# A two-layer feature-crossing tower: scratch rows loaded in interleaved order, and six of sixteen layer-two chunks split into rounded and residual parts

**Trace summary.** One profiled execution on the slowest core, in us unless ns is written; L12 is line 12 of the kernel. 1 busy time (PEld: TensorE's weight loads), 2 busy tenths in 40 slices (PEclk: granted clock), 3 DMA queues, 4 the chain that ended last, 5 costly groups with the idle time before them and its releaser, 6 DMA issues.

```text
span 1181.4 us, 13803 instructions
## 1 busy us (share of the span) xinstructions
PE 1139.1 (96%) x2660; PEld 506.7 (43%) x2660; DVE 819.4 (69%) x710; ACT 553.8 (47%) x2251; POOL 129.4 (11%) x165
## 2 busy tenths in 40 slices
PE   1779999999999999999999999999999999999999
PEld 0234444444444444444444444444444444444443
DVE  1658677886666787666778766678866667876660
ACT  0436454445455444545444545544454554445432
POOL 4111111100111110111110011111011111000000
PEclk9889999999999999999999999999999999999999
DMA  7999667877666786766687766678776668876010
GB/s 181 239 215 214 156 159 163 199 170 171 159 155 158 180 197 161 168 157 157 157 196 181 172 157 157 158 169 199 161 176 158 155 158 185 188 165 157 21 36 0
DMA packets 75981, 190.89 MB, mean 162 GB/s; under 512 B 16257, under 2 KB 32129, under 8 KB 75842
## 3 DMA queue, kind: packets, MB, share of 16 engines
q1 hardware_dynamic: 69778, 183.62, 66.6%
q0 software_dynamic: 4096, 4.20, 2.0%
q10 hardware_dynamic: 2096, 2.96, 0.8%
HBM read 174.99 MB, written 15.73 MB: 161 GB/s over the span
## 4 chain that ended last, share of the span: by engine, by line
PE 92%; DMA 3%; SPq 3%; issue 1%; ACT 0%; POOL 0%; DVE 0%; DVEq 0%; ACTq 0%; POOLq 0%
PE acc L490 72%; PE acc L471 17%; DMA embedded<-fetched 2%; SPq L208 2%; PE acc L477 1%; DMA rot<-embedded 1%; SPq L200 1%; PE hid L529 1%; POOL fetched L171 0%; ACT hid L372 0%; DMA fetched<-in_tables,rows_now 0%; DVE plain L309 0%; DMA rows_sb<-in_bases 0%; PE acc L524 0%; PE acc L535 0%
## 5 line engine op out<-in xcount | busy, mean ns | idle before, releaser
L490 PE MATMUL acc<-plain,w_sb 128*128 128x512 f32 x2048 | 890.4, 595 | 8.6 <-DVE plain L309 8.6
L309 DVE TENSOR_TENSOR plain<-hid,rot 128x1024 f32<-128x1024 f32 x512 | 605.5, 1217 | 286.0 <-PE acc L490 282.1
L490 PEld LDWEIGHTS acc<-plain,w_sb 128*128 128x128 f32 x2048 | 390.8, 191 | 490.3 <-issue 479.1
L381 ACT ACTIVATE acc<-acc,b_sb 64x64 f32<-64x64 f32 (+1 forms) x1008 | 290.9, 305 | 200.5 <-PE acc L490 199.6
L372 ACT ACTIVATE hid<-acc,b_sb 32x1024 f32<-32x1024 f32 (+1 forms) x192 | 205.9, 1073 | 337.8 <-DVE plain L309 249.8
L471 PE MATMUL acc<-plain,w_sb 128*128 128x512 f32 x512 | 227.9, 598 | 28.5 <-DVE plain L290 26.8
L381 ACT ACTIVATION_READ_ACCUMULATOR acc<-acc,b_sb (+2 forms) x1008 | 228.1, 226 | 0.4
L290 DVE TENSOR_TENSOR plain<-unrot,rot 128x1024 f32<-128x1024 f32 x128 | 155.3, 1213 | 19.9 <-DMA rot<-embedded 19.7
L471 PEld LDWEIGHTS acc<-plain,w_sb 128*128 128x128 f32 x512 | 97.6, 192 | 153.0 <-issue 147.8
L171 POOL DMA_INDIRECT fetched<-in_tables,rows_now x128 | 122.8, 959 | 57.2 <-issue 31.2
L166 POOL COPY rows_now<-rows_sb 128x4 int32 (+1 forms) x32 | 5.9, 186 | 810.0 <-DMA embedded<-fetched 810.0
(11 more groups left out here) (22 smaller groups left out, 19.7 us busy)
## 6 DMA issues: line engine op xcount, KB each, us to landing
rot<-embedded SPq DMA_DIRECT2D x576, 256.0 KB, 4.9
unrot<-embedded SPq DMA_DIRECT2D x64, 256.0 KB, 3.8
embedded<-fetched SPq DMA_DIRECT2D x64, 128.0 KB, 4.5
embedded<-fetched SPq DMA_DIRECT2D x96, 64.0 KB, 3.6
fetched<-in_tables,rows_now POOLq DMA_INDIRECT x128, 4.2
w_sb<-in_w ACTq DMA_DIRECT2D x1, 1024.0 KB, 5.4
embedded<-fetched SPq DMA_DIRECT2D x32, 32.0 KB, 5.0
rot<-in_wt ACTq DMA_DIRECT2D x1, 512.0 KB, 4.8
```

The costliest lines, as they stand in the source:

```text
L309: nc.vector.tensor_tensor(plain2[:, c % PLAIN2_SLOTS, :], hid[:, arr, :], rot[:, par, j, :], ALU.mult).then_inc(plain2_ready, 1)
L381: done = nc.scalar.activation(acc[rows, at], acc[rows, at], ACT.Relu, bias=bias[rows, :], accum_out=sums[rows, bass.ds(t * SAMPLES + n, 1)])
L490: done = nc.tensor.matmul(acc[:, at], w2_sb[:, c, :], plain2[:, c % PLAIN2_SLOTS, at], start=(c == 0), stop=(c == CHUNKS2 - 1))
```

**Starting point.**

| | before |
|---|---|
| time, median of 3 runs | 1183.59 us (1182.18 to 1184.41) |
| profiled execution: time / span | 1183.22 us / 1181.4 us |
| TensorE matmul busy (PE) | 1139.1 us, 96% |
| VectorE busy (DVE) | 819.4 us, 69% |
| ScalarE busy (ACT) | 553.8 us, 47% |
| GpSimd busy (POOL) | 129.4 us, 11% |
| SyncE's and ScalarE's large transfers (queue q1) | 183.62 MB, 66.6% of 16 DMA engines' span |
| granted TensorE clock | 0.994 of full speed |
| chain that ended last | PE 92%, DMA 3%, SyncE's issuing 3% |

**Computes.**

```python
e = stack([tbl_f[ids[:, f]] for f in range(32)], axis=1)      # 512 x 32 x 64

def cin_layer(h, h0, W, b):
    Wr = W.reshape(W.shape[0], h.shape[1], h0.shape[1])
    return relu(einsum('bhd,bmd,ohm->bod', h, h0, Wr) + b[None, :, None])

x1 = cin_layer(e, e, W1, b1)                                  # 128 outputs
x2 = cin_layer(x1[:, :64], e, W2, b2)                         # 128 outputs
z = sum(concatenate([x1[:, 64:], x2], axis=1), axis=-1)
h = relu(concatenate([z, dense_ctx], axis=1) @ W_top1 + b_top1)
y = relu(h @ W_top2 + b_top2) @ W_top3
```

**Change tried.** Scratch keeps 64 rows for a tile (the 32 fields twice) in place of 120, written by two transfers in place of six. Partition p now holds field p // 4 in its copy p % 4, and each load is one transfer over 128 partitions in place of two over 64. Six chunks of layer two (1, 4, 6, 9, 11, 14) are split: VectorE writes the product to a ring of its own (`product`), ScalarE rounds it to fp32r (`part_hi`), GpSimd subtracts that from the product (`part_lo`), and TensorE runs three fp32r matmuls for each bank in place of one f32 matmul: rounded by rounded weights, residual by rounded weights, rounded by residual weights. The weights of these chunks are split once, before layer two of the first tile. The ring of the other ten chunks has five slots in place of eight; the rings of the parts have four. GpSimd's gathers stand between its subtractions. The weights are laid out to match the new order of the partitions.

```diff
-HALF = P // 2
-SHIFTS = (0, 1, 2, 3, 8, 9, 10, 11)
-
-SEGMENTS = ((0, 24, 8), (8, 0, 32), (40, 0, 32), (72, 16, 16), (88, 0, 16), (104, 0, 16))
-BACK_AT, PLAIN_AT, SHIFTED_AT, HALF_SHIFT = 0, 8, 40, 4
-SCRATCH_ROWS = 120
-MID_BACK = 8
+COPIES = P // FIELDS
+SCRATCH_ROWS = 2 * FIELDS
+MID_SHIFT = FIELDS // 2
...
 PLAIN1_SLOTS = CHUNKS1
-PLAIN2_SLOTS = 8
+SPLIT2 = (1, 4, 6, 9, 11, 14)
+PLAIN2_SLOTS = 5
+PART_SLOTS = 4
+FETCH_AFTER = (0, 1, 3, 4)
...
         plain1 = sb("plain1", [P, PLAIN1_SLOTS, COLS])
         plain2 = sb("plain2", [P, PLAIN2_SLOTS, COLS])
+        product = sb("product", [P, PART_SLOTS, COLS])
+        part_hi = sb("part_hi", [P, PART_SLOTS, COLS], F32R)
+        part_lo = sb("part_lo", [P, PART_SLOTS, COLS], F32R)
         mid_product = sb("mid_product", [P, COLS])
...
-            def step(t, par, turn):
-                rows_of(t + 3, 1 - par, turn)
-                for g in range(GATHERS):
-                    fetch(1 - par, g)
+            def step(t, par, turn, fetching=True):
+
+                if fetching:
+                    rows_of(t + 3, 1 - par, turn)
+                for k in range(S2):
+                    slot = (S2 * par + k) % PART_SLOTS
+                    pool.wait_ge(hi_ready, S2 * t + k + 1)
+                    nc.gpsimd.tensor_tensor(part_lo[:, slot, :], product[:, slot, :], part_hi[:, slot, :].bitcast(F32),
+                                            ALU.subtract).then_inc(lo_ready, 1)
+                    if fetching and k in FETCH_AFTER:
+                        fetch(1 - par, FETCH_AFTER.index(k))
 
             step(0, 0, 1)
             with pool.Fori(0, (TILES - 4) // 2) as i:
                 step(2 * i + 1, 1, i + 2)
                 step(2 * i + 2, 0, i + 2)
+            for t in range(TILES - 3, TILES):
+                step(t, t % 2, None, fetching=False)
...
-                for row, field, n in SEGMENTS:
-                    dst = scratch[bass.ds(t, 1), row:row + n, :]
+                for copy in range(2):
+                    dst = scratch[bass.ds(t, 1), copy * FIELDS:(copy + 1) * FIELDS, :]
                     sp.dma_start(dst.rearrange("o m (s c) -> (o m) s c", s=PER_GATHER),
-                                 fetched[field * PER_GATHER:(field + n) * PER_GATHER, par, :]
-                                 ).then_inc(spread_done[par], 16)
-
-            def halves(out, t, first_row, half_step, loaded):
-
-                for half in range(2):
-                    row = first_row + half * half_step
-                    sp.dma_start(out[half * HALF:(half + 1) * HALF, :],
-                                 scratch[bass.ds(t, 1), row:row + HALF, :].rearrange("o m c -> (o m) c")
-                                 ).then_inc(loaded, 16)
-
-            def shifted(t, par, j, loaded):
-                halves(rot[:, par, j, :], t, SHIFTED_AT + SHIFTS[j], HALF_SHIFT, loaded)
+                                 fetched[:, par, :]).then_inc(spread_done[par], 16)
+
+            def fields_from(t, first, copy_step):
+
+                rows = scratch[bass.ds(t, 1), first:first + FIELDS, :].rearrange("o m c -> (o m) c")
+                return bass.AP(tensor=rows.tensor, offset=rows.offset,
+                               ap=[[COLS, FIELDS], [copy_step * COLS, COPIES], [1, COLS]])
 
...
-                halves(unrot, t, PLAIN_AT, 0, unrot_loaded[par])
+                sp.dma_start(unrot[:], fields_from(t, 0, 0)).then_inc(unrot_loaded[par], 16)
...
-                    shifted(t, par, j, rot_a_loaded[par][j])
+                    sp.dma_start(rot[:, par, j, :], fields_from(t, j, CHUNKS1)).then_inc(rot_a_loaded[par][j], 16)
...
+
+            def split_weights():
+                dve.wait_ge(w2_rounded, S2)
+                for k, c in enumerate(SPLIT2):
+                    done = nc.vector.tensor_tensor(w2_lo[:, k, :], w2_sb[:, c, :], w2_hi[:, k, :].bitcast(F32),
+                                                   ALU.subtract)
+                done.then_inc(w2_ready, 1)
...
-                    dve.wait_ge(plain2_free, N2 * t + c + 1)
-                    nc.vector.tensor_tensor(plain2[:, c % PLAIN2_SLOTS, :], hid[:, arr, :], rot[:, par, j, :],
-                                            ALU.mult).then_inc(plain2_ready, 1)
+                        dve.wait_ge(rot_b_loaded[par], 16 * (ROTS - CHUNKS1) * (turn + 1))
+                    if c in SPLIT2:
+                        k = S2 * par + SPLIT2.index(c)
+                        before = S2 * t + SPLIT2.index(c) + 1 - PART_SLOTS
+                        if not (isinstance(t, int) and before <= 0):
+
+                            dve.wait_ge(lo_ready, before)
+                        out, ready = product[:, k % PART_SLOTS, :], product_ready
+                    else:
+                        dve.wait_ge(plain2_free, N2 * t + plain_before(c) + 1)
+                        out, ready = plain2[:, (N2 * par + plain_before(c)) % PLAIN2_SLOTS, :], plain2_ready
+                    nc.vector.tensor_tensor(out, hid[:, arr, :], rot[:, par, j, :], ALU.mult).then_inc(ready, 1)
...
+            def round2(t, par, k):
+                slot = (S2 * par + k) % PART_SLOTS
+                act.wait_ge(product_ready, S2 * t + k + 1)
+                act.wait_ge(parts_free, S2 * t + k + 1)
+                nc.scalar.activation(part_hi[:, slot, :], product[:, slot, :], ACT.Copy).then_inc(hi_ready, 1)
+
+            def step(t, par, first=False, ahead=2):
 
                 if not first:
                     hidden_rows(t, 1)
                     for piece in range(4):
                         sums1(0, piece)
                     round1(1)
+                round2(t, par, 0)
                 if ahead == 0:
 
...
                 if not first:
                     for piece in range(4):
                         sums2(t - 1, piece)
+                        if piece == 1:
+                            round2(t, par, 1)
+                else:
+                    round2(t, par, 1)
+                round2(t, par, 2)
                 if ahead > 0:
                     hidden_rows(t + 1, 0)
-                    for piece in range(4):
+                round2(t, par, 3)
+                for piece in range(4):
+                    if ahead > 0:
                         sums1(t + 1, piece)
+                    if piece == 1:
+                        round2(t, par, 4)
+                round2(t, par, 5)
                 if ahead > 1:
                     round1(t + 2)
 
             round1(0, first=True)
             hidden_rows(0, 0, fresh=True)
-            step(0, first=True)
+            act.wait_ge(w2_loaded, 32)
+            for k, c in enumerate(SPLIT2):
+                nc.scalar.activation(w2_hi[:, k, :], w2_sb[:, c, :], ACT.Copy).then_inc(w2_rounded, 1)
...
-                    pe.wait_ge(plain2_ready, N2 * t + c + 1)
-                    for at in banks:
-                        done = nc.tensor.matmul(acc[:, at], w2_sb[:, c, :], plain2[:, c % PLAIN2_SLOTS, at],
-                                                start=(c == 0), stop=(c == CHUNKS2 - 1))
-                    done.then_inc(plain2_free, 1)
-
-            pe.wait_ge(w1_ready, 3)
+                    if c in SPLIT2:
+                        k = SPLIT2.index(c)
+                        slot = (S2 * par + k) % PART_SLOTS
+                        pe.wait_ge(lo_ready, S2 * t + k + 1)
+                        for w, parts in ((w2_hi, part_hi), (w2_hi, part_lo), (w2_lo, part_hi)):
+                            for at in banks:
+                                done = nc.tensor.matmul(acc[:, at], w[:, k, :], parts[:, slot, at],
+                                                        start=False, stop=False)
+                        done.then_inc(parts_free, 1)
+                    else:
+                        slot = (N2 * par + plain_before(c)) % PLAIN2_SLOTS
+                        pe.wait_ge(plain2_ready, N2 * t + plain_before(c) + 1)
+                        for at in banks:
+                            done = nc.tensor.matmul(acc[:, at], w2_sb[:, c, :], plain2[:, slot, at],
+                                                    start=(c == 0), stop=(c == CHUNKS2 - 1))
+                        done.then_inc(plain2_free, 1)
+
+            pe.wait_ge(w1_ready, 2)
             layer1(0, first=True)
-            pe.wait_ge(w2_loaded, 32)
+            pe.wait_ge(w2_ready, 1)
             layer2(0, 0, chunks=range(START_CHUNKS))
             layer1(1)
             layer2(0, 0, chunks=range(START_CHUNKS, CHUNKS2))
```

More of the change, by code:

```diff
@@ L43 @@
 TOP_AFTER_CHUNKS = 9
-assert CHUNKS2 % PLAIN2_SLOTS == 0
+assert 2 * (CHUNKS2 - len(SPLIT2)) % PLAIN2_SLOTS == 0 and 2 * len(SPLIT2) % PART_SLOTS == 0
+assert 0 not in SPLIT2 and CHUNKS2 - 1 not in SPLIT2
 def cin_tower(nc, tables, ids, bases, w1a, w1b, w1c, w1d, b1, w2, b2, dense_t, wa, wb, bt1, wt2, bt2, wt3, y):
@@ L69, in cin_tower @@
         unrot = sb("unrot", [P, COLS])
-        rot8 = sb("rot8", [P, COLS])
+        rot16 = sb("rot16", [P, COLS])
```

(62 more changed lines are left out.)

27 lines of the change are left out of this document (14 added, 13 removed).

**Forecast.** The prediction took TensorE to bound the kernel where the change acts. Its terms were 1183.6 - 59 (loop) + 4 (start) = 1128.6 us, given as 1128 us with a range of 1110 to 1158.

**After the run.** Run time went down by 5.0%.

The changed kernel takes 1123.59 us (median of 4 runs, 1123.07 to 1124.73), the kernel before 1183.1 us on the same chip. The ratio is 0.9497, with a 95% interval of 0.9481 to 0.9514: 59.5 us less.

What follows compares the result with a forecast made beforehand.

Steps and rivals of the forecast that it cites:

- The price of the matmuls: Layer two on TensorE: an fp32r matmul takes 0.235 us, an f32 one 0.859; 12 replacements save 1.85 us per tile.
- No starving: Layer two in the loop: the plain ring of five slots holds over 8 us of TensorE's work, so TensorE isn't starved.
- The saving forecast for the loop: Layer two on TensorE: 1.85 us less per tile, all on the path, 59 us over 32 tiles.
- GpSimd's subtraction at 2 to 3 us: Six subtractions per tile on GpSimd: 2 to 3 us each expected, with room for 4.7 us each in a 33 us tile.
- The way to a slower kernel: GpSimd's subtractions take over 5.5 us each, tile 37 us or more, kernel near 1240 us; chance of slower 0.10.
- VectorE gets nothing: Steady tile: the change adds no work to VectorE, while ScalarE gets six roundings, about 6.4 us.
- Half as many load transfers and fewer scratch rows bring little, since loads don't set the pace in the loop: Loads and scratch: the new layout was claimed to bring little, as loads don't set the loop's pace.
- where 2 were counted: Start of the kernel: shorter spreading gains 2 us.
- The start loses 6 us: Start, tile 0: chunk 1's late rounding and subtraction, and splitting the weights before it, lose 6 us.
- the wait for chunk 1: Tile 0, layer two: chunk 1's rounding stands behind one begun at 50.12 us; with the subtraction, TensorE gets it near 55 us.
- The start was forecast 4 us longer: Start of the kernel: 6 us lost and 2 gained by shorter spreading, entered in the sum as plus 4 us.

**Why the prediction was right, and which steps of it missed.**

The forecast was 1128 us with a range of 1110 to 1158; the kernel takes 1123.6 us, and 1183.1 before. The main cause is the one forecast: in six of sixteen chunks of layer two, three fp32r matmuls of 0.231 us replace one f32 matmul of 0.858 us on TensorE, which hardly rests in the loop. The steady tile went from 34.79 to 33.12 us, and with the new loads alone, and no chunk split, it stayed at 34.79 us. That gives 53.6 us over 32 tiles; the start and the end together are about 6 us shorter. In order, the new loads bring 19.7 us (1183.1 to 1163.4) and the split then 39.8 us net (1163.4 to 1123.6). The order matters: with each load cut in two over 64 partitions the split brings 48.8 us (1177.3 to 1128.5).

- **The price of the matmuls, right.** It was read as 0.23 us from the two fp32r matmuls that the kernel already had, and taken as 0.235, for 1.85 us a tile. With GpSimd's subtractions cut to 64 columns the tile was 32.82 us long, which makes it 0.231 us and 1.97 us a tile.
- **"No starving" in the loop, nearly right.** TensorE waits 0.30 us for the residual of chunk 14 in each tile, so 1.67 of the 1.97 us arrive. The saving forecast for the loop was 59 us; 32 tiles at 1.675 us are 53.6.
- **GpSimd's subtraction at 2 to 3 us, right:** 2.37 us undisturbed, 2.5 on average, far from the 4.7 us for which there was room. The way to a slower kernel, with subtractions of 5.5 us and a tile of 37 us or more, didn't come. Its price, near 1240 us, was also added up too low: 32 tiles of 37 us and the 70 us outside the tiles (1183.6 less 32 of 34.8) make 1254 us.
- **"VectorE gets nothing", wrong in its time.** It gets no instruction more in the loop but 4.6 us more in each tile (25.45 to 30.03). Its operations with two inputs in SBUF and GpSimd's subtractions hold each other up: their means went from 1.22 us to 1.50, 2.60 and 3.15, and came back to 1.22 or 1.23 with GpSimd's subtraction cut to 64 columns. The multiply with one input in PSUM kept its 1.21 us. That kernel took 1113.4 us, so the subtraction's length and its collisions together cost about 10 us. By the Trainium skill's page "SBUF — State Buffer", section "Who interferes with whom", a VectorE instruction with two SBUF inputs contends with a GpSimd one that reads SBUF, and one with a single SBUF input does not; the trace agrees with both halves.
- **"Half as many load transfers and fewer scratch rows bring little, since loads don't set the pace in the loop", the step that failed.** It is true of the loop and was carried over to the start, where loads do set the pace: before the change the DMA engines were full (share 1.04 to 1.05) from 20 to 60 us. The new scratch rows and loads alone, with no chunk split, brought 19.7 us, where 2 were counted. With all engines full, between 25 and 35 us, loads over 128 partitions ran at 415 GB/s and ones over 64 partitions at 248. When the loads of the unsplit kernel were cut in two over 64 partitions it took 1177.3 us, so 13.9 of the 19.7 us are the span of partitions; 5.8 are shorter spreading, fewer rows and their order, which no run parts. In the split kernel the same cut cost 4.9 us only (1128.5), as the split has waits of its own at the start. The Trainium skill's page "SBUF — State Buffer", section "Can I just issue two DMAs to hit both halves?", says that only one transfer spanning all 128 partitions reaches all 16 ports; the rates agree: two transfers by columns, each over 128 partitions, kept 395 GB/s, and two by partitions fell to 259.
- **"The start loses 6 us", too small beside the new loads.** Against the kernel with the loads alone, the split delays the middle product of tile 2 by 13.2 us (77.43 to 90.64). That has three parts, of which the third was not in the forecast: layer two began 3.4 us later, about 2.5 of them behind the splitting of the weights; the wait for chunk 1, forecast to end near 55 us, was real (7.4 us, to 49.07 us); and TensorE ran at a granted clock of 0.50 from 35 to 50 us, its lower level of 1.2 GHz, after it had idled, which cost about 4 us. With loads over 64 partitions, as before the change, the split's loss outside the loop is only about 4 us (32 tiles at 1.66 us less the 48.8 us that it brings there), near the 6 forecast: the slow loads hide most of it. But the place of the first rounding in ScalarE's order isn't what it costs: with the first two roundings put forward chunk 1 began 7.4 us earlier, and the time was 1123.5 us. TensorE then waited 3.85 us for the residual of chunk 14 in the same tile, since VectorE's work for tile 2 began no earlier than before, and twice ran into a subtraction.

So the total was nearer than its terms, and that was in part luck. The loop was forecast to give 59 us and gave 53.6. The start was forecast 4 us longer; at tile 2 the kernel was 7.3 us ahead, of which 1.7 belong to layer two of the first tile, so the start was 5.7 us shorter. The two misses had opposite signs. Two things are left open: whether the 0.30 us in each tile would go with the collision alone, as no run kept the subtraction at full length without it, and what the split would bring on the old scratch rows, as no run had that.

**What to carry to other kernels.**

A matmul's price for another type can often be read from one already in the trace, if sums over many neighbours are taken and not the modelled length of one. Judge loads by the stretch where their engines are full, not by the loop: there the partitions that a transfer spans count, and neither its size nor its number did. When work goes to GpSimd, look at which of VectorE's operations read SBUF twice, and expect these to grow. And when two edits both act on the start, price them together: here the split brought 39.8 us with fast loads and 48.8 with slow ones.

**What the runs showed of the hardware that was not expected.**

With the DMA engines' share above 1.0 in each case, the queues moved 395 to 415 GB/s where loads spanned 128 partitions and 248 to 259 where they spanned 64. Transfers of 256 KB in runs of 2 KB (395 GB/s) lost little against 512 KB in runs of 4 KB (415).

Where a VectorE operation with two inputs in SBUF met GpSimd's subtraction, which has two as well, the rows read as if whichever came first kept the other waiting to about its end. VectorE's multiply of 1.22 us, begun 0.73 us after a GpSimd subtraction, took 2.73 us and ended 1.08 us after it. Its subtraction over 64 partitions, also 1.22 us alone, took 3.25 us in the steady tile and again ended 1.08 us after GpSimd's. The other way round, a GpSimd subtraction of 2.37 us grew to 3.29 us when VectorE's multiply had started 0.12 us ahead of it.

TensorE's lower clock made the waits of the start dearer than their length: after it had mostly idled from 32 to 49 us, three pairs of fp32r matmuls took 2.72 us in place of 1.39, at a granted clock of 0.50 in the stretch before. With the loads alone it waited 3.6 us in the same place, and the granted clock stayed at 1.00.
